# Layer 1's first four projection parts ahead of the last batch's transposes

**Profiler page.** One profiled execution on the slowest core, in us unless ns is written; L12 is line 12 of the kernel. 1 busy time (PEld: TensorE's weight loads), 2 busy tenths in 40 slices (PEclk: granted clock), 3 DMA queues, 4 the chain that ended last, 5 costly groups with the idle time before them and its releaser, 6 DMA issues.

```text
span 1441.4 us, 28560 instructions
## 1 busy us (share of the span) xinstructions
PE 1303.4 (90%) x10154; PEld 1092.1 (76%) x10154; DVE 992.3 (69%) x1906; ACT 881.4 (61%) x2349; POOL 734.4 (51%) x893
## 2 busy tenths in 40 slices
PE   5458999999999997996999999999999999988995
PEld 5347887887888885665888888888888888875664
DVE  2625666666666685666787878888877878875664
ACT  5235665665666674555576667676767666675654
POOL 0165877686787741545344434433443444443665
PEclk9678999999999998998999999999999999998998
DMA  7110111201011002001000100001000000000000
GB/s 270 44 52 23 60 24 38 67 19 42 16 24 45 16 9 81 1 1 48 0 1 2 70 2 1 1 4 68 1 1 1 24 1 2 1 1 1 14 18 29
DMA packets 14266, 40.50 MB, mean 28 GB/s; under 512 B 2992, under 2 KB 7600, under 8 KB 12976
## 3 DMA queue, kind: packets, MB, share of 16 engines
q1 hardware_dynamic: 14128, 38.69, 8.6%
HBM read 28.20 MB, written 2.10 MB: 21 GB/s over the span
## 4 chain that ended last, share of the span: by engine, by line
PE 78%; DVE 8%; ACT 5%; issue 5%; POOL 3%; DMA 1%; ACTq 0%; SPq 0%; POOLq 0%; DVEq 0%
PE ps L913 67%; PE ps L1005 5%; PE ps L1115 2%; PE ps L1140 2%; ACT y L485 1%; PE ps L1025 1%; DVE fhf L713 1%; DVE ft L707 1%; POOL fhl L525 1%; DVE bnst L474 1%; DMA lraw<-in_wlora 1%; ACT fhh L620 1%; DVE p L1646 1%; ACT fsig L652 0%; DVE y L686 0%
## 5 line engine op out<-in xcount | busy, mean ns | idle before, releaser
L1495 DVE TENSOR_TENSOR pTl<-ps,pTh 128x1024 f16<-128x1024 f32 (+3 forms) x128 | 105.4, 823 | 130.9 <-ACT pTh L1250 130.9
L525 POOL TENSOR_TENSOR fhl<-fhf,fhh 128x512 fp32r<-128x512 f32 x64 | 81.6, 1275 | 144.4 <-ACT fhh L620 144.2
L830 POOL TENSOR_TENSOR swp<-swp,sinq 64x1024 f32<-64x1024 f32 x31 | 75.8, 2446 | 141.5 <-DMA swp<-qf 141.5
L1232 ACT ACTIVATE E<-ps,negm 128x512 f32<-128x512 f32 (+3 forms) x256 | 132.4, 528 | 3.0 <-DVE negm L1489 2.9
L1312 ACT ACTIVATE E<-ps,negm 128x128 f32<-128x128 f32 (+3 forms) x256 | 133.0, 533 | 0.0
L1250 ACT ACTIVATE pTh<-ps 128x1024 f16<-128x1024 f32 (+3 forms) x128 | 90.2, 704 | 64.1 <-PE ps L1005 61.5
L1489 DVE TENSOR_REDUCE negm<-ps 128x2 f32<-128x1024 f32 (+3 forms) x128 | 104.7, 818 | 30.3 <-PE ps L913 27.6
L913 PE MATMUL ps<-mask,identb 128*128 128x128 bf16 x512 | 118.0, 231 | 0.0
L913 PE MATMUL ps<-fxh,wug 128*128 128x512 f16 x256 | 103.1, 403 | 14.3 <-DVE fhf L713 14.2
L1632 DVE TENSOR_REDUCE negm<-ps 128x2 f32<-128x256 f32 (+3 forms) x128 | 104.6, 818 | 14.2 <-PE ps L913 13.8
L870 POOL TENSOR_TENSOR rfin<-oss,rl 128x2 f32<-128x2 f32 x64 | 14.7, 230 | 194.8 <-ACT osq L1345 194.8
(11 more groups left out here) (247 smaller groups left out, 5102.2 us busy)
## 6 DMA issues: line engine op xcount, KB each, us to landing
swp<-qf SPq DMA_DIRECT2D x64, 128.0 KB, 2.3
wraw<-in_ffn SPq DMA_DIRECT2D x8, 768.0 KB, 4.5
raw<-in_w1qkv SPq DMA_DIRECT2D x4, 1024.0 KB, 4.8
rawabs<-in_ffn_abs SPq DMA_DIRECT2D x3, 1024.0 KB, 14.9
xraw<-in_xT SPq DMA_DIRECT2D x1, 2048.0 KB, 7.8
rawqn<-in_w0qn SPq DMA_DIRECT2D x4, 512.0 KB, 3.8
rawo<-in_w0o SPq DMA_DIRECT2D x4, 512.0 KB, 5.1
y<-in_x SPq DMA_DIRECT2D x1, 2048.0 KB, 13.0
```

Of the source, the lines that this page charges most:

```text
L525: nc.gpsimd.tensor_tensor(fhl[:, e], fhf[:, e % 2], r(fhh[:, e]), ALU.subtract).then_inc(f.hl, 1)
L830: nc.gpsimd.tensor_tensor(swp[64:128, w], swp[64:128, w], sinq[64:128, :].unsqueeze(1).broadcast_to([64, 2, S]), ALU.mult).then_inc(s_rope ...
L1232: last = nc.scalar.activation(E0[:, n % 2, j, 0:kw(i)], o[:, 0:kw(i)], ACT.Exp, bias=negm[:, n % 4, j:j + 1], accum_out=lsum[:, n % 8, j:j ...
L1495: nc.vector.tensor_tensor(pTl0[:, n % 3, :, 0:width], o[:, :, 0:width], pTh0[:, n % 3, :, 0:width], ALU.subtract).then_inc(a0.tpl, 1)
```

**Starting point.**

| what | value |
|---|---|
| median of three runs | 1438.97 us (1436.44 to 1440.08) |
| the profiled execution's own time | 1443.18 us |
| its span in the profile | 1441.4 us |
| PE busy | 1303.4 us, 90% of the span |
| DVE, ACT, POOL busy | 69%, 61%, 51% |
| chain that ended last, PE's share | 78% |
| PE busy in 666 to 679 us, granted clock | 3.46 of 13.00 us, 0.64 |
| PE busy in 679 to 690 us, granted clock | 10.49 of 11.00 us, 0.80 |
| PE busy in 690 to 700 us, granted clock | 9.35 of 10.00 us, 1.00 |
| last batch's eight transposes on PE (L504) | start 675.13 us, 1.95 us together |

**Reference program.**

```python
x = _layernorm(x + L0_attn(x))       # low-rank q and kv, 16 heads, rotary part, causal softmax
x = _layernorm(x + L0_ffn(x))        # ternary weights, silu(up) * gate, 1024 wide
x = _layernorm(x + L1_attn(x))       # differential attention
x = _layernorm(x + L1_ffn(x))        # ternary weights, RMS norm of the hidden values

# L1_attn, cut
qkv = x @ Wqkv_w.T + Wqkv_b
q = q.reshape(B, S, H // 2, 2, D)    # H = 16, D = 128
k = k.reshape(B, S, KV // 2, 2, D)   # KV = 8
v = v.reshape(B, S, KV // 2, 2 * D)
p = softmax(q1 @ k1.T) - lam * softmax(q2 @ k2.T)    # causal
o = p @ v
o = o * rsqrt(mean(o * o) + EPS) * subln_w * (1.0 - LAMBDA_INIT)
return o @ out_w.T + out_b
```

**Modification.** On PE the slots -7 to -4 (projection parts 0 to 3) stand ahead of the last batch's transposes, which now come at the beginning of slot -3. In place of the wait for all four batches in xTl, PE waits for three of them and for the last sum into y. On ACT and DVE the last batch's `xt_high` and `xt_low` come at the beginning of slot -5, behind the reading of parts 0 and 1. The two helpers are lifted out of the feed-forward functions so that the slots can call them.

```diff
@@ helpers
+        def xt_high(act, f, b):
+            act.wait_ge(f.xt[POST], b + 1)
+            at = 2 * (ring_of(False)[1][("post", b)] % 2)
+            nc.scalar.activation(xTh[:, :, bass.ts(b, S)], ps[:, at:at + 2, :], ACT.Copy).then_inc(f.xh[POST], 1)
+
+        def xt_low(dve, f, b):
+            dve.wait_ge(f.xh[POST], b + 1)
+            at, w = 2 * (ring_of(False)[1][("post", b)] % 2), bass.ts(b, S)
+            nc.vector.tensor_tensor(xTl[:, :, w], ps[:, at:at + 2, :], r(xTh[:, :, w]), ALU.subtract).then_inc(f.xl[POST], 1)
@@ ffn_pe
             if rms:
                 squares(B - 1)
-            else:
-                transposes(POST, B - 1)
@@ ffn_act
                 early(NE)
                 normalize(act, f, POST, B - 1)
-                xt_high(B - 1)
@@ ffn_dve
             if not rms:
                 early(NE)
-                xt_low(B - 1)
@@ PE
-            pe.wait_ge(f0.xl[POST], B)
+            pe.wait_ge(f0.xl[POST], B - 1)
+            pe.wait_ge(f0.add, B)
             for n in SLOTS_1:
+                if n == FIRST1 + 4:
+                    transposed(pe, f0, POST, B - 1, 2)
                 if 0 <= n < UNITS0:
                     scores1(n)
@@ ACT
             for n in SLOTS_1:
+                if n == FIRST1 + 2:
+                    xt_high(act, f0, B - 1)
@@ DVE
             for n in SLOTS_1:
+                if n == FIRST1 + 2:
+                    xt_low(dve, f0, B - 1)
```

More of the change, by code:

```diff
@@ L645, in ffn_act @@
                     if b >= 2 and e == 0 and not rms:
-                        xt_high(b - 2)
+                        xt_high(act, f, b - 2)
                     act.wait_ge(f.ug, n + 1)
@@ L666, in ffn_act @@
             else:
-                xt_high(B - 2)
+                xt_high(act, f, B - 2)
                 early(NE)
                 normalize(act, f, POST, B - 1)
-                xt_high(B - 1)
         def ffn_dve(dve, f, rms, early=None):
             order, place = ring_of(rms)
[L675 to L678, removed]
             def add(b):
@@ L703, in ffn_dve @@
                     if b >= 2 and e == 0 and not rms:
-                        xt_low(b - 2)
+                        xt_low(dve, f, b - 2)
                     at = 2 * (place[("chunk", n)] % 2)
@@ L724, in ffn_dve @@
             if not rms:
-                xt_low(B - 2)
+                xt_low(dve, f, B - 2)
             add(B - 1)
```

**After the run.** Faster: a run takes 0.59% less time than it did.

The changed kernel takes 1429.95 us (median of 8 runs, 1424.72 to 1432.86), the kernel before 1438.84 us (8 runs, 1436.24 to 1440.13). The ratio is 0.9941, with a 95% interval of 0.9929 to 0.9954: faster by 8.9 us, 0.6%. The page after, with the execution's own time of 1431.89 us, begins

A forecast was written before the change was run, and what follows sets the result against it. PE was taken to bound layer 1; four parts filling its pause and the copies leaving its path, less what queued copies give back, summed to 8.2 us. Forecast 1430.8 us, 8 times in 10 between 1427.5 and 1434.5.

The forecast's parts named there:

- PE bounds what follows, so the gain stays: From the first scores on: PE bounds what follows, so the summed 8.2 us is all on the path.
- the parts fill idle time: Layer 1's start: parts 0 to 3 start at about 669.3 us and fill PE's idle time, ending by 675 to 677.
- the mixed clock of before: Parts 0 to 3 on PE: 7.4 us at the clock they had before the change, against 5.6 us at full clock.
- the splitting copies leave PE's path: Before the projection parts: two copies splitting the transposes, 1.03 and 1.24 us, leave PE's path; part 4 begins about 10 us earlier.
- the prediction's strongest case against itself: First score slots: ACT and DVE queue binds, PE's clock falls in new pauses, whole gain lost, 1440 us; within 0.3% 0.08.
- the end of the transposes: Ahead of part 4: PE's transposes end near 676.5 us, with the normalization done and ACT free at 675.0.
- two figures: Parts 0 to 3: 7.4 us at the mixed clock, or 5.6 us if PE keeps full clock across the shorter pause.
- The prediction's marks: Start of the first scores: near 682.4 us after the change, against about 691 us before.
- its stated sum: Whole gain at layer 1's start, after part is given back to queued copies: 8.2 us, all on the path.

**Why the prediction was right.**

The change puts the first four projection parts of layer 1, which need batch 0 alone, ahead of the last batch's transposes, which wait for its normalization. Forecast was 1430.8 us (1427.5 to 1434.5); measured were 1429.95 us against 1438.84 us before, ratio 0.9941 (0.9929 to 0.9954).

**The main cause.** PE (TensorE) had stood still behind the last down product while the last batch was summed, normalized, transposed and copied. The four parts now run in that pause, and PE goes on to part 4 without waiting for the last batch's copies. From the start of the last sum into y to the first scores the kernel took 23.2 us before and 15.3 us after, 7.9 us less, in both traces of the changed kernel against the one trace of before. From that sum to the start of layer 1's feed-forward layer it is 7.70 us less. Of the 7.9 us, not waiting for the copies brings 3.1 us by itself (with the transposes back ahead of part 0, the first scores came after 20.1 us). Running four parts in the pause brings 5.4 us by itself (with the wait for the copies put back ahead of part 4, they came after 17.9 us). The two overlap by 0.6 us; what makes the overlap was not taken apart. The whole times do not divide this way: the first of these kernels was 6.9 us faster than before and the second 8.2 us, each far more than its share at the first scores, and what brings the rest is not shown.

**That PE bounds what follows, so the gain stays.** Right. From the first scores to layer 1's feed-forward layer the traces of before and after differ by 0.2 us (613.5 and 613.8 us), and five other traces, with their first scores 13.9 to 20.1 us after the start of the sum, took 613.5 to 613.8 us as well. One does not: with two parts ahead it took 615.0 us. The Trainium skill, Perfetto Trace Analysis, section Identifying Performance Opportunities, advises to interleave stretches whose busiest engines differ, and to make the dependency behind a gap start sooner. The traces agree in part: PE is the busiest engine on both sides of the border, 103 of 117 us in layer 0's feed-forward layer and 598 of 614 us behind the first scores, but in the pause between them DVE, POOL and ACT work in turn without it, and PE work from behind the border filled that pause, worth 5.4 us. The dependency behind the pause, the normalization, starts no sooner.

**That the parts fill idle time.** Right, with a limit. The forecast was 7.4 us for the four parts at the mixed clock of before, or 5.6 us at full clock, ending by 675 to 677 us. They took 7.2 us, from 668.51 to 675.73 us, and overran the end of the normalization (674.23 us) by 1.5 us. At the first scores four parts are not worth more than two: with two ahead they came after 15.1 us, no later than with four.

**That the splitting copies leave PE's path.** Right for part 4 only, which begins 9.4 us after the start of the sum (19.0 us before). Of these 9.6 us 1.7 us are given back up to the first scores, 5.9 us behind part 4's start where it was 4.2 us. The copies stay in the chain, as the prediction went on to say: ACT waited for the late transposes before it read part 2, and the first scores waited for part 4's low copy. With the late copies behind the reading of parts 2 and 3 the first scores came after 13.9 us, 1.4 us sooner. So the prediction's strongest case against itself, a queue on ACT and DVE and a low clock behind new pauses, came true in kind. It cost 1.4 us for the order of the copies and 0.9 us for the pause ahead of part 0, and not the whole gain.

**The size.** The first scores were forecast 14.5 us after the start of the sum (682.4 less 667.93 us); it was 15.3 us. The term mis-sized is the end of the transposes, put near 1.5 us behind the normalization; they ended at 676.8 us, 2.5 us behind it, because the parts ran at the low clock and overran. That the clock would fall in a pause of 1.4 us was left open between two figures; it fell to half for about 3.6 us. With that pause taken away, parts 0 and 1 took 2.8 us instead of 4.4 us, and the first scores came after 14.4 us. The prediction's marks lay 8.6 us apart (691 less 682.4 us) and its stated sum was 8.2 us, with no reason given for the difference; measured were 7.9 us. That the first scores stand at 682.42 us in the trace after, just where the prediction put them, is chance: its last sum starts 0.8 us sooner than in the trace of before.

**What the sum doesn't hold.** That the forecast time is within 1 us of the measured one is partly luck. The measured 8.9 us is 1.2 us more than the 7.70 us that the traces place in the changed stretch. The interval (6.6 to 10.2 us, by the ratios) has room for both. The two profiled spans differ by 11.3 us. Of that 0.7 us lies ahead of layer 0's feed-forward layer, and 2.8 us lies between the start of layer 1's feed-forward layer and the end, where the code is the same and the granted clock of a stretch of 21 us is 0.84 before and 0.92 after. The same stretch had 0.92 in the changed kernel's second trace and with the wait for the copies put back, and 1.00 with no parts ahead, with two ahead, with the late copies moved back and without the pause. Whether the change has a hand in this clock is not shown.

**What to carry to other kernels.**

Where an engine stands still at a layer's border for a chain of small steps of the last batch, look for work of the next layer that needs only earlier batches, and put in about as much as ends with the chain: at the first scores two parts did what four did. (Their whole times, 5.8 and 8.9 us under before, were not the same, and that difference is not explained.) Then look at who reads the results, because the queue moves there. The order of the readers' copies was worth 1.4 us at the first scores after the change. And measure such a change from mark to mark inside the trace: the changed kernel's 15.30 us repeated to a hundredth, while whole times of one kernel lay up to 9 us apart.

**What the runs showed of the hardware.**

PE's clock fell behind some short pauses and not behind others. In the changed kernel PE paused 1.43 us between the last down product and part 0, and ran at half clock, 1.2 GHz, through most of the next 3.6 us. The view by windows of the changed kernel (window, length, busy time of PE, PEld, DVE, ACT and POOL, granted clock, DMA share, GB/s):

```profile
669.00:672.00 3.00, 3.00 (x8) 2.33 (x8) 2.75 (x16) 0.00 (x0) 1.57 (x4) 0.50 0.39 49
672.00:676.00 4.00, 4.00 (x25) 3.46 (x25) 1.41 (x4) 3.23 (x6) 0.12 (x1) 0.96 0.83 345
```

At 0.50 the 512-column matmuls start 0.43 us apart, at 1.00 they start 0.23 us apart. The Trainium skill, TensorE: Matmul & The Clock Gate, Part 1, gives 426.7 ns and 215.7 ns for these; the first agrees, the second is a little shorter than here, where it agrees with the f16 matmuls of the feed-forward layer (0.21 to 0.22 us apart at 1.00). With no pause ahead of part 0 the same matmuls started 0.23 us apart. In that kernel the clock fell behind a pause of 1.59 us ahead of the transposes. A pause of 1.19 us in the run with two parts ahead had no such effect (windows of that kernel):

```profile
664.00:668.00 4.00, 3.52 (x9) 2.83 (x10) 3.67 (x20) 0.00 (x0) 1.60 (x4) 0.61 0.18 25
668.00:672.00 4.00, 2.81 (x20) 2.25 (x20) 1.45 (x4) 3.85 (x7) 0.66 (x2) 0.96 0.87 353
```

The feed-forward layer of layer 0, up to its last sum, took either 113.8 to 113.9 us or 116.9 us in all eight traces, and the same kernel showed both. The mean granted clock of this stretch was 0.99 in the four short ones and 0.96 in the four long ones. The difference is PE at half clock in two places, about 1.5 us each: in the stretch's first 512-column matmuls (near 560 us), and behind the transposes at 622 us. At the second place both traces of the changed kernel show the same pause of 1.01 us, the same eight transposes, and then 512-column matmuls of 0.63 us in the first trace and 0.38 us in the second:

```profile
622.65 1.06 PE L504 MATMUL ps<-ident,y 128*128 128x128 f32 x8 [1.01 <-ACT y L485]
...
624.99 0.63 PE L909 MATMUL ps<-fxl,wug 128*128 128x512 f16 x1
```

```profile
624.34 0.38 PE L909 MATMUL ps<-fxl,wug 128*128 128x512 f16 x1
```

So the length of a pause does not by itself say whether the clock falls behind it. Two kernels that differ by less than 3 us can't be told apart by one whole time each.
